# Normalisation, transposes and products ahead of three routed MLPs, as one stage each

## The diff under test

The three stretches become one stage each. In it TensorE transposes tile i and, two tiles behind, forms the products of tile i-2 from a ring of four transposed tiles. The rows are written to DRAM from that stage, and the wait for their landing moves into `dispatch_stage`. In layer 3's FFN the second normalisation factor is worked out from the first, and ScalarE scales the rows. In layer 3's attention the first norm's second pass is replaced by a factor (`r1`), its weights are multiplied into the value and gate matrices, and the gates are worked out from the logits of the first normalised tiles and the values, with constants from a few small products. The addition of X1 to H moves into the MLP stage.

```diff
         nc = kit.nc
         self.paired, self.width = paired, 2 * FULL if paired else D
+        self.saved, self.saves = nc.alloc_semaphore(name=f"{what}_saved"), 0
...
+        if route.saves:
+            @block.sync
+            def _(sp):
+                sp.wait_ge(route.saved, 16 * route.saves)
...
-            if direct is not None:
-                X, coef, both, acc = direct
-                link(v.tensor_reduce(both[:], coef[:], AX.X, ALU.add))
+            if ahead is not None:
+                ahead(link, v)
...
-                    if direct is not None and i < TN:
-                        link(v.scalar_tensor_tensor(acc[:, i, :], X[:, i, :], both[:, i:i + 1], acc[:, i, :],
-                                                    ALU.mult, ALU.add))
+                    if beside is not None and i < TN:
+                        beside(link, v, i)
...
+def front_stage(kit, route, H, stats, X1, w, bias, coef, kind, best=None, Z=None, meanwhile=None, after=(), loads=()):
...
+    RING = 4
...
+        @block.gpsimd
+        def _(pool):
+            nc.gpsimd.memset(wide[:, :, E:STREAM], 0.0).then_inc(widened, 1)
+            pool.wait_ge(*after[0])
+            nc.gpsimd.tensor_copy(wide[:, :, 0:E], w[:]).then_inc(widened, 1)
+            nc.gpsimd.iota(rank[:], pattern=[[-1, E]], base=E, channel_multiplier=0,
+                           allow_small_or_imprecise_dtypes=True).then_inc(made, 1)
+        @block.sync
+        def _(sp):
+            for arrived, to, of in loads:
+                sp.dma_start(to, of).then_inc(arrived, 16)
+            if Z is None:
+                sp.wait_ge(normed, TN)
+            else:
+                sp.wait_ge(scaled, TN)
+            rows, of = route.rows.rearrange("(p i) d -> p i d", i=TN), X1 if Z is None else Z
+            sp.dma_start(rows[:, :, 0:D], of[:]).then_inc(route.saved, 16)
+            sp.dma_start(rows[:, :, D:2 * FULL], of[:, :, FULL:D]).then_inc(route.saved, 16)
+            for sem, count in after:
+                sp.wait_ge(sem, count)
+        @block.tensor
+        def _(pe):
+            for n in range(BUSY):
+                nc.tensor.matmul(turned[1][:, 0, 0:128], kit.ident[:, 0:KP], kit.ident[:], start=True, stop=True)
+            for i in range(TN + 2):
+                if i < TN:
+                    pe.wait_ge(normed, i + 1)
+                    if i >= SLOTS:
+                        pe.wait_ge(evacuated, i - SLOTS + 1)
+                    for k in range(HALVES):
+                        ins = nc.tensor.transpose(turned[i % SLOTS][:, k, 0:TP], X1[:, i, k * KP:(k + 1) * KP], kit.ident[:])
+                    ins.then_inc(pe_done, 1)
+                b = i - 2
+                if b == 0:
+                    pe.wait_ge(widened, 2)
+                if b >= 0:
+                    pe.wait_ge(evacuated, b + 1)
+                    for k in range(HALVES):
+                        ins = nc.tensor.matmul(p_logits[:, b * E:b * E + STREAM], xT[b % RING][:, k, :], wide[:, k, :],
+                                               start=(k == 0), stop=(k == 1))
+                    ins.then_inc(product_done, 1)
+        @block.scalar
+        def _(act):
+            a_ = nc.scalar.activation
+            nc.scalar.preload_act_table(ACT.Sqrt)
+            act.wait_ge(var_ready, 1)
+            a_(std[:], var[:], ACT.Sqrt).then_inc(std_ready, 1)
+            z = 0
+            for i in range(TN):
+                if Z is not None and i == 2:
+                    act.wait_ge(more_ready, 1)
+                    a_(root[:], more[:], ACT.Sqrt).then_inc(root_ready, 1)
+                act.wait_ge(pe_done, i + 1)
+                if i >= RING:
+                    act.wait_ge(product_done, i - RING + 1)
+                a_(xT[i % RING][:], turned[i % SLOTS][:, :, 0:TP], ACT.Copy).then_inc(evacuated, 1)
+                if Z is not None and i >= 12:
+                    if z == 0:
+                        act.wait_ge(c_ready, 1)
+                    for z in range(z, min(z + 2, TN) if i < TN - 1 else TN):
+                        a_(Z[:, z, :], X1[:, z, :], ACT.Identity, scale=c[:, z:z + 1]).then_inc(scaled, 1)
+                    z += 1
+            act.wait_ge(shifted, 1)
+            a_(p[:], p[:], ACT.Exp).then_inc(exped, 1)
+        @block.vector
+        def _(dve):
...
+            refine(rstd, std, var)
+            for i in range(TN):
+                v.tensor_scalar(X1[:, i, :], H[:, i, :], mean[:, i:i + 1], rstd[:, i:i + 1], ALU.subtract,
+                                ALU.mult).then_inc(normed, 1)
+                if i == 1 and Z is not None:
+                    link(v.tensor_tensor(more[:], rstd[:], rstd[:], ALU.mult))
+                    v.tensor_scalar(more[:], more[:], -LN_EPS, 1.0 + 0.25e-6, ALU.mult, ALU.add).then_inc(more_ready, 1)
+            if Z is not None:
+                dve.wait_ge(root_ready, 1)
+                refine(c, root, more)
+                dve.sem_inc(c_ready, 1)
+            if meanwhile is not None:
+                for sem, count in after:
+                    dve.wait_ge(sem, count)
+                meanwhile(link)
+            dve.wait_ge(product_done, TN)
+            if bias is None:
+                link(v.tensor_copy(p[:], logits))
+            else:
+                link(v.tensor_tensor(p[:], logits, across(bias, 1, TN), ALU.add))
+            link(v.tensor_reduce(top[:], p[:], AX.X, ALU.max))
+            v.tensor_tensor(p[:], p[:], across(top[:], 2, E), ALU.subtract).then_inc(shifted, 1)
...
-            X1, XT = sb("x", [TP, TN, D], ctx=inner), sb("xT", [KP, HALVES, WIDTH], ctx=inner)
+            X1 = sb("x", [TP, TN, D], ctx=inner)
             best, w, b = sb("best", [TP, TN], ctx=inner), sb("w", [KP, HALVES, E], ctx=inner), sb("b", [TP, E], ctx=inner)
             arrived, loads = pending(kit, "l1f_load", [
                 (w[:], dram["L1_ffn_router_w"].rearrange("(k r) w -> r k w", k=HALVES)),
                 (b[:], dram["L1_ffn_router_b"].partition_broadcast(TP))])
-            norm_stage(kit, H, TP, dst=X1, dst_t=XT, stats=stats, after=[arrived, l2a_arrived],
-                       loads=loads + l2a_loads + ex.pending())
-            router_stage(kit, "l1f_router", [XT[:, 0, :], XT[:, 1, :]], [w[:, 0, :], w[:, 1, :]], b[:], route.picks[0], "one",
-                         best=best, save=(X1, route.rows), meanwhile=lambda link: l2a_constants(link, kit.nc.vector, l2a))
+            front_stage(kit, route, H, stats, X1, w, b[:], None, "one", best=best, after=[arrived, l2a_arrived],
+                        loads=loads + l2a_loads + ex.pending(),
+                        meanwhile=lambda link: l2a_constants(link, kit.nc.vector, l2a))
             dispatch_stage(kit, route, best=best)
...
+def l3a_front_stage(kit, route, H, stats, X, Y, vectors, after, loads):
...
+    W = DH + E
+    RING = 4
+    SPLIT = 14
...
+        c_v, c_g, c_s = con[:, 0:DH], con[:, DH:W], con[:, W:W + E]
+        c_spread = con[:, W + E:W + E + DH * E].rearrange("p (e j) -> p j e", j=E)
+        route.saves = 2
...
+        @block.sync
+        def _(sp):
+            for arrived, to, of in loads:
+                sp.dma_start(to, of).then_inc(arrived, 16)
+            sp.wait_ge(kept, SPLIT)
+            sp.wait_ge(kept_too, TN - SPLIT)
+            rows = route.rows.rearrange("(p i) d -> p i d", i=TN)
+            sp.dma_start(rows[:, :, 0:D], Y[:]).then_inc(route.saved, 16)
+            sp.dma_start(rows[:, :, D:2 * FULL], Y[:, :, FULL:D]).then_inc(route.saved, 16)
+        @block.tensor
+        def _(pe):
+            def constants():
+                pe.wait_ge(spread_ready, 1)
+                at = 0
+                for of, by, n in ((wv, gb1[:, 1, :], DH), (wg, gb2[:, 1, :], E), (wide[:, :, DH:W], None, E),
+                                  (spread[:].rearrange("r k e j -> r k (e j)"), None, DH * E)):
+                    for k in range(HALVES):
+                        rows = kit.ones[0:KP, 0:TP] if by is None else by[:, k:k + 1].broadcast_to([KP, TP])
+                        ins = nc.tensor.matmul(p_con[:, at:at + n], rows, of[:, k, :], start=(k == 0), stop=(k == 1))
+                    at += n
+                ins.then_inc(con_done, 1)
...
+            q = 0
+            for i in range(TN + 2):
+                if i < TN:
+                    pe.wait_ge(normed, i + 1)
+                    if i >= SLOTS:
+                        pe.wait_ge(evacuated, i - SLOTS + 1)
+                    for k in range(HALVES):
+                        ins = nc.tensor.transpose(turned[i % SLOTS][:, k, 0:TP], X[:, i, k * KP:(k + 1) * KP], kit.ident[:])
+                    ins.then_inc(pe_done, 1)
+                b = i - 2
+                if b == 0:
+                    pe.wait_ge(widened, 1)
+                    pe.wait_ge(weights_ready, 2 * HALVES)
+                if b >= 0:
+                    if b == PARTS[q][1]:
+                        q += 1
+                    at = (b - PARTS[q][0]) * W
```

(117 more changed lines are left out.)

125 lines of the change are left out of this document (added).

## The computation

```python
def _L1_ffn_ref(hidden_states, router_w, router_b, w1, w2, w3):
    route = jax.nn.softmax(hidden_states @ router_w + router_b, axis=2)
    max_prob = jnp.max(route, axis=2).reshape(-1, 1)
    max_ind = jnp.argmax(route, axis=2).reshape(-1)
    ...
        oe = jax.nn.silu(xe @ w1[e]) * (xe @ w2[e]) @ w3[e]
    ...

def _L3_attn_ref(x, ln1_g, ln1_b, Wq, bq, Wk, bk, Wv, bv, ln2_g, ln2_b, Wg, bg, W1, b1, W2, b2):
    ...
    k = jnp.broadcast_to(k, (b, s, H, HD))
    v = jnp.broadcast_to(v, (b, s, H, HD))
    ...
    attn = jax.nn.softmax(jnp.einsum('bshd,bsgd->bshg', q, k) * scale, axis=-1)
    out = jnp.einsum('bshg,bsgd->bshd', attn, v)
    ...
    h = _layernorm(x, ln1_g, ln1_b)
    h = _attention(h, Wq, bq, Wk, bk, Wv, bv)
    x = res + h
    res = x
    h = _layernorm(x, ln2_g, ln2_b)
    h = _moe(h, Wg, bg, W1, b1, W2, b2)
    return res + h

def _L3_ffn_ref(x, gate_w, w13, w2, norm_w):
    logits = xf.astype(jnp.float32) @ gate_w.T
    probs = jax.nn.softmax(logits, axis=-1)
    top_p, top_i = jax.lax.top_k(probs, TOP_K)
    ...
    z = 2.0 * buf
    z = z * jax.lax.rsqrt(jnp.mean(z * z, axis=-1, keepdims=True) + EPS)
    ...
h = h + _L1_ffn_ref(_layernorm(h, axis=-1), ...)
h = h + _L3_attn_ref(_layernorm(h, axis=-1), ...)
h = h + _L3_ffn_ref(_layernorm(h, axis=-1), ...)
```

## Where the time went without the edit

| what | value |
|---|---|
| median of 3 runs | 2673.54 us |
| the profiled execution's own time | 2665.11 us |
| its span | 2663.1 us |
| granted TensorE clock, mean, as a share of full speed | 0.774 |
| TensorE matmul busy | 1698.0 us (64%) |
| VectorE busy | 1482.7 us (56%) |
| ScalarE busy | 1118.8 us (42%) |
| layer 1's FFN: normalisation starts, dispatch starts | 1185.44, 1224.28 us |
| layer 3's attention: first load, dispatch starts | 1970.71, 2084.70 us |
| layer 3's FFN: normalisation starts, dispatch starts | 2280.88, 2336.18 us |
| layer 3's FFN: one MLP tile of 51 (weight issue at 2459.20, the next at 2463.80) | 4.6 us |
| l3a_bg, from issue to landing | 2.6 us |

### One profiled run, no edit

How to read it: one execution, slowest core, us unless ns; L and a number is a source line. 1 busy time by engine, 2 the same in 40 slices (tenths; PEclk the granted TensorE clock), 3 DMA queues, 4 the chain that set the end, 5 groups by cost and what they waited for, 6 DMA issues and landing times. The chain is left out here.

```text
span 2663.1 us, 36557 instructions
## 1 busy us (share of the span) xinstructions
PE 1698.0 (64%) x11814; PEld 1379.9 (52%) x11814; DVE 1482.7 (56%) x2902; ACT 1118.8 (42%) x2264; POOL 334.4 (13%) x415
## 2 busy tenths in 40 slices
PE   3688869578242776644995523233966498449993
PEld 2366748366231443524993422222753498349992
DVE  6588841521586999575235599997243300553223
ACT  5466742223254787620223288882324154102220
POOL 0000000057200000001420000000000242024430
PEclk9688869689665888856997755555986699669996
DMA  3100000235300000013651000000020253327763
GB/s 82 58 17 17 21 22 1 76 106 159 104 0 5 5 6 3 1 41 117 222 170 53 3 6 4 5 1 0 12 76 25 90 182 116 123 92 225 220 214 130
DMA packets 135522, 187.20 MB, mean 70 GB/s; under 512 B 49408, under 2 KB 110276, under 8 KB 135220
## 3 DMA queue, kind: packets, MB, share of 16 engines
q1 hardware_dynamic: 117431, 148.14, 17.9%
q0 software_dynamic: 15360, 35.05, 4.6%
q10 hardware_dynamic: 2556, 1.77, 0.3%
HBM read 148.35 MB, written 32.96 MB: 68 GB/s over the span
## 5 line engine op out<-in xcount | busy, mean ns | idle before, releaser
L950 DVE TENSOR_TENSOR 48_l3f_mlp_hidden<-48_l3f_mlp_gate,48_l3f_mlp_first 128x512 f32<-128x512 f32 x51 | 35.1, 688 | 172.3 <-ACT 48_l3f_mlp_gate L927 105.3
L2101 PE MATMUL 14_pla_line<-14_pla_low,ident 128*128 128x435 f32 x96 | 67.9, 874 | 62.0 <-ACT 14_pla_low L2149 62.0
L842 PE MATMUL 48_l3f_mlp_first<-48_l3f_mlp_xT,48_l3f_mlp_w 128*128 128x128 f32 x816 | 101.1, 278 | 0.0
L2301 PE MATMUL 30_log_int_turned<-identb,30_log_int_ratio 128*87 128x128 bf16 x272 | 32.7, 315 | 107.3 <-DVE 30_log_int_ratio L2819 107.3
L842 PEld LDWEIGHTS 48_l3f_mlp_first<-48_l3f_mlp_xT,48_l3f_mlp_w 128*128 128x128 f32 x816 | 96.9, 195 | 0.0
L1160 PE MATMUL 2_performer_p_u<-perf_proj,2_performer_yT 96*87 96x384 f32 x204 | 90.2, 590 | 9.2 <-DVE 2_performer_arg L1322 8.0
L964 DVE TENSOR_TENSOR 42_l3a_mlp_y<-42_l3a_mlp_second,l3a_experts_b_rows 128x192 f32<-128x192 f32 x29 | 10.4, 358 | 135.9 <-PE 42_l3a_mlp_second L856 115.5
L2301 PEld LDWEIGHTS 30_log_int_turned<-identb,30_log_int_ratio 128*87 128x87 bf16 x272 | 29.1, 193 | 108.9 <-DVE 30_log_int_ratio L2819 108.9
L2312 PE MATMUL 30_log_int_p_out<-l2a_vb,30_log_int_wT 87*87 87x16 bf16 x384 | 30.9, 222 | 83.3 <-ACT 30_log_int_wT L2741 83.3
L966 DVE TENSOR_SCALAR 9_l0f_mlp_y<-9_l0f_mlp_second,l0f_routing_weight 128x192 f32<-128x192 f32 x51 | 21.3, 418 | 108.1 <-DMA l0f_results<-9_l0f_mlp_y,l0f_routing_put 82.4
L206 ACT ACT_TABLE_LOAD x10 | 12.8, 1283 | 161.8 <-PEq L979 55.4
(11 more groups left out here) (911 smaller groups left out, 5263.1 us busy)
## 6 DMA issues: line engine op xcount, KB each, us to landing
48_l3f_mlp_w<-in_L_ffn_w_dram SPq DMA_DIRECT2D x51, 768.0 KB
26_l1f_mlp_w<-in_L_ffn_w_dram SPq DMA_DIRECT2D x29, 768.0 KB, 4.8
42_l3a_mlp_w<-in_L_attn_W_dram SPq DMA_DIRECT2D x29, 576.0 KB, 3.9
9_l0f_mlp_w<-in_L_ffn_down_w_dram SPq DMA_DIRECT2D x102, 96.0 KB
l3a_experts_w<-in_L_attn_W_dram SPq DMA_DIRECT2D x8, 576.0 KB, 8.4
14_pla_blocks<-l1a_qkb SPq DMA_DIRECT2D x192, 5.4 KB, 1.8
l1f_experts_w<-in_L_ffn_w_dram SPq DMA_DIRECT2D x8, 384.0 KB, 6.7
30_log_int_blocks<-l2a_qkb SPq DMA_DIRECT2D x192, 5.4 KB, 1.8
```

The source lines that it names most:

```text
L842: nc.tensor.matmul(to(t + a * PAIRS), of[:, t + a * PAIRS, :], at[:, 0, :], start=(t == 0), stop=True, skip_group_check=True)
L950: v.tensor_tensor(hidden[j % 2][:], gate[j % 2][:], first[j % 2][1][:, 0, 0:HT, :], ALU.mult).then_inc(hidden_done, 1)
L2101: nc.tensor.matmul(to_w[:, n], kit.ident[:], of_w[:, n], start=start, stop=stop)
L2301: ins = nc.tensor.transpose(turned[:, n // 8, (n % 8) * 128:(n % 8 + 1) * 128], w[:, n * NT:(n + 1) * NT], kit.identb[:])
```

## On the chip

Change in run time: -2.9%.

The kernel takes 2599.49 us, the median of four runs (2588.15 to 2606.28), against 2675.19 us for the kernel before in the same session (four runs, 2667.28 to 2696.01). The ratio is 0.9713, 95% interval 0.9677 to 0.9748: 75.7 us less by the medians. The profiled execution took 2588.15 us at a mean granted clock of 0.779.

The account below looks back on a forecast made before the run. Each barrier-ended stage was taken to last as long as its slowest engine. Savings of 55 us (layer 3's attention), 20 (layer 3's FFN) and 5 to 6 (layer 1's FFN) took 80 off 2673.5: 2594 us, range 2577 to 2612.

Parts of the forecast that it names:

- the overlap of transposes, copies and products, tile by tile: All three fronts: transposes, evacuations and products overlap tile by tile, instead of other engines idling behind each stage's slowest; 80 us in all.
- 55 us less to its dispatch: Layer 3's attention, first load to dispatch: 114 us before; dispatch was to start near 2030, 55 us less.
- VectorE's work on the parts: Layer 3's attention: from near 1996 to near 2016, addition 4.56 us, statistics 5.82, values and gates about 9.
- a tile on TensorE: Layer 3's attention: 0.35 us for transposes and 0.67 for products per tile, 22 us for 22 tiles.
- The wait for the small loads: Layer 3's attention: ScalarE waits for small loads, last issued at 1975.4, so normalised tiles begin near 1981 instead of 1974.
- 20 us less: Layer 3's FFN: products end near 2307 instead of 2327, 20 us less.
- the second normalisation and the separate products go: Layer 3's FFN: both disappear as separate work, so products end 20 us earlier.
- ScalarE's scaled rows fit beside it: Layer 3's FFN: ScalarE's scaling of rows fits beside the fused stage's other work; no time was added for it.
- 5 to 6 us less: Layer 1's FFN: VectorE's constants start at 1195 instead of 1201, making it 5 to 6 us shorter.
- VectorE's constants for the next layer end last: Layer 1's FFN: VectorE's 18 us of constants, not the products, end last.
- The feared loss in the last MLP: Last MLP: denser work costs TensorE clock, 40% on 4.6 us for 51 tiles adds 94 us; slower outcome's chance 0.02.

## Looking back

### Why the prediction was right

The forecast was 2594 us, 2577 to 2612; the kernel takes 2599.5. **The main cause is work that went (passes, stages with their ends, and copies made half tile by half tile), not that transposes and products interleave, nor that one set of transposes serves values and gates.** The three stretches ahead of the MLPs lost 76.9 us (303.7 to 226.8). With transposes and products apart again in all three, and with two sets of transposes in layer 3's attention, they took 243.8 us: 59.9 of the 76.9 us were still there. Some 9 of these 59.9 us are, by an estimate from the traces, not work that went but TensorE's clock: the products of the gates in layer 3's attention and those of layer 3's FFN took 12.2 us each at a granted clock of 1.00 in that kernel, before 14.6 and 14.8 us at 0.83 and 0.82, and its two phases of transposes ran at 0.75 and 0.99 instead of 0.50, worth about 4 us (below). The forecast gave the overlap of transposes, copies and products, tile by tile, as its reason; that is the smaller part. The passes, stages and copies that went are the larger. What was taken back singly in the changed kernel:

| taken back | its stretch, us |
|---|---|
| layer 3's FFN: second normalisation as its own stage | +14.8, of which 1.6 is a lower clock in the dispatch |
| layer 3's attention: transposes and products apart | +10.6 |
| layer 3's attention: first normalisation as its own stage, then again in the fused one | +8.0 |
| layer 3's FFN: transposes and products apart | +3.4 |
| layer 3's attention: two sets of transposes in two fused stages | +0.7 |
| layer 1's FFN: transposes and products apart | +0.05 |
| layer 3's attention: all of its old stages | +50.8 |

The 10.6 us probably hold a share of the clock too. With transposes first it stayed at 0.50 through them and averaged 0.63 in the first products, and VectorE got its constants 34.0 us after the first load instead of 23.4. With two sets of transposes and phases apart it rose within the transposes, and the constants came after 28.5 us, 6.3 later than with two interleaved sets (22.2).

**Layer 3's attention, forecast 55 us less to its dispatch: 52.0 less.** It took 114.0 us before and takes 62.0 now (1966.12 to 2028.12); 59.3 were forecast. The step that failed most is VectorE's work on the parts. It was put at 20 us, the addition and the statistics from their old durations and "about 9" for values and gates, and measured 24.0 (1989.55 to 2013.55). VectorE's operations in this stretch of the changed kernel (line, engine, operation, tiles, shapes, count; busy us, mean ns of one; idle before):

```profile
L2118 DVE BATCH_NORM_STATS2 stats<-l3a_x 128x6 f32<-128x192 f32 x22 | 6.1, 344 | 0.1
L2119 DVE TENSOR_TENSOR 34_l3a_front_prod<-34_l3a_front_val,34_l3a_front_con 128x768 f32<-128x768 f32 x2 | 3.1, 1533 | 0.0
L2116 DVE TENSOR_TENSOR l3a_x<-l3a_x,34_l3a_front_val 128x1152 f32<-128x1152 f32 x2 | 2.7, 1358 | 0.1
L2119 DVE TENSOR_TENSOR 34_l3a_front_prod<-34_l3a_front_val,34_l3a_front_con 128x640 f32<-128x640 f32 x2 | 2.6, 1286 | 0.0
L2116 DVE TENSOR_TENSOR l3a_x<-l3a_x,34_l3a_front_val 128x960 f32<-128x960 f32 x2 | 2.3, 1158 | 0.1
L2120 DVE TENSOR_REDUCE 34_l3a_front_gate<-34_l3a_front_prod 128x48 f32<-128x768 f32 x2 | 1.9, 953 | 0.1
L2120 DVE TENSOR_REDUCE 34_l3a_front_gate<-34_l3a_front_prod 128x40 f32<-128x640 f32 x2 | 1.6, 820 | 0.1
```

Gate products and their sums are 9.2 us, the values and the small additions nearly 3 more: some 12 where 9 were allowed, and addition and statistics came to 11.1 instead of 10.4 in parts. These 4 us were half made up: VectorE starts 23.4 us after the first load instead of 25.3, with a tile on TensorE at 0.765 us at full clock instead of 1.02. That the forecast came so near is in part luck of this kind. The wait for the small loads was read rightly: the tiles begin 9.8 us after the first load, 10.3 forecast. From the dispatch's start to the MLP it takes 30.1 us instead of 27.9, so that the stretch as a whole is 49.9 us shorter. The forecast had no such term. Once over 100 semaphores are in use, the kernel clears them ahead of its next stage and waits for all engines; the stretch holds one such clearing before and after, but before it lay ahead of the router (copies end at 2056.94, the next stage starts at 2059.32), now it lies behind the dispatch (2054.80 to 2057.40). So some 2 of the 52.0 us have only moved.

Of these 49.9 us, runs isolate 10.6 for interleaving, 8.0 for the double normalisation and 0.7 for the one set of transposes; the addition of X1 to H, a stage of 5.6 us before (2079.1 to 2084.7), is now done in the MLP, which kept its length (152.8 and 152.7 us). About 25 us are left that no run isolates. They lie in what the old stages did and the fused ones, one or two, do not; the traces show candidates: 44 copies a set, one for each half of a tile, that set the pace of most transposes at 0.81 us a tile, where there is now one copy a tile; statistics taken in a phase of their own (5.82 us); and stage ends, of which the part had six and now has one. The copies have the largest size. ScalarE's two sets in the kernel before:

```profile
1990.76 17.66 ACT L222 ACTIVATE l3a_xT<-36_norm_turned,l3a_gb 96x128 f32<-96x128 f32 x44 [2.58 <-PE 36_norm_turned L237]
...
2039.28 17.66 ACT L222 ACTIVATE l3a_xT<-38_norm_turned,l3a_gb 96x128 f32<-96x128 f32 x44 [2.57 <-PE 38_norm_turned L237]
```

From the first transposition to the last copy a set took 18.4 us there, at a granted clock of 0.50. With transposes first and one copy a tile it took 13.4 us at the same clock, and with two sets and phases apart 12.0 and 10.7 us at 0.75 and 0.99. So of the 37.1 us that layer 3's attention still gains with two sets and phases apart, 14.0 lie in these two phases: about 10 by the copies and 4 by the clock.

**Layer 3's FFN, forecast 20 us less: 22.3.** The forecast had the second normalisation and the separate products go. The first is the larger part: as a stage of its own it costs 13.1 us at the same clock in the dispatch, products apart cost 3.4. TensorE's products end 23.1 us after the stretch begins, forecast 26, because a tile is shorter than was assumed. That ScalarE's scaled rows fit beside it failed by 2.0 us: with the second normalisation in its own stage, the fused stage without those rows has its products 1.4 us sooner (21.8 us after the stretch begins), and VectorE waits 0.41 instead of 1.09 us for the exponential. The store of the rows holds nothing up: it is issued by 2254.2, ahead of the end of the stage at 2258.7. Some 6 us of the 22.3 are neither that stage nor interleaving, and no run isolates them; the products' clock (14.8 us at 0.82 before, 12.2 at 1.00 with phases apart) fits 2.6 of them.

**Layer 1's FFN, forecast 5 to 6 us less: 4.8.** The forecast said that VectorE's constants for the next layer end last. They do, and start 10.5 us into the stretch instead of 15.4. Undoing the interleaving cost 0.05 us there, where runs of the same code differ by up to 1.1 us. Ahead of the constants VectorE waited another 1.0 us for a load of theirs.

**The feared loss in the last MLP,** a lower clock for 94 us (its 40% came from no row), did not come: from its first weight load to the end of the program it takes 288.85 us against 288.56.

### What to carry to other kernels

Where stages are fused, count first what the fusion deletes (a pass, its statistics, a stage's end) and only then what overlaps; in this kernel, running transposes and products as two phases again cost 14 of 76.9 us. Interleaving two engines is worth what it lets the third begin earlier: 10.6 us where VectorE waited for constants, nothing where it had other work to do. Saving one engine a second set of transposes gained 0.7 us, because it paid for it with about 9 us of products and sums on the engine that then set the length. Before a difference of two stretches is put down to the edit, compare the granted clock in the stages that the edit left alone: here one of them was 1.6 us longer by its clock in three of the kernels.

### What the runs showed of the hardware

TensorE's granted clock stayed at the lower level (0.50, 1.2 GHz) through three phases of transposes in layer 3's attention, and rose where transposes and products alternated. Busy time in stretches (us; PE, PEld, DVE, ACT, POOL busy with counts; granted clock; DMA share; GB/s), first of the kernel before, two phases of transposes:

```profile
1990.00:2006.90 16.90, 13.12 (x42) 5.09 (x42) 7.87 (x22) 14.94 (x40) 0.00 (x0) 0.50 0.56 178
2038.50:2056.00 17.50, 13.65 (x44) 5.33 (x44) 6.11 (x22) 15.50 (x42) 0.00 (x0) 0.50 0.00 0
```

then of the kernel after, its interleaved tiles:

```profile
1976.40:1982.00 5.60, 5.47 (x22) 4.84 (x23) 5.57 (x21) 2.01 (x6) 0.00 (x0) 0.50 1.09 327
1982.00:1986.60 4.60, 4.60 (x38) 4.52 (x37) 2.72 (x12) 2.18 (x6) 0.00 (x0) 1.00 1.10 328
1988.40:1998.20 9.80, 9.73 (x76) 9.39 (x75) 8.31 (x17) 4.36 (x12) 0.00 (x0) 1.00 0.08 28
```

and of the kernel with transposes first (the phase of transposes, then products):

```profile
1986.00:1999.60 13.60, 11.69 (x44) 5.32 (x45) 8.32 (x32) 8.45 (x23) 0.00 (x0) 0.50 1.02 317
1999.60:2007.40 7.80, 7.79 (x36) 7.80 (x37) 0.00 (x0) 0.00 (x0) 0.00 (x0) 0.63 0.00 0
2009.20:2016.50 7.30, 7.22 (x54) 6.98 (x52) 6.46 (x14) 0.30 (x1) 0.00 (x0) 1.00 0.00 0
```

Each of these began at 0.50 after a pause of TensorE (20.61 and 14.97 us in the kernel before, 8.04 in the kernel after, in spite of 18 warming matmuls ahead of the pause). At 0.50 an interleaved tile takes 1.5 us, at 1.00 0.765. Phases of transposes are not always slow. With two stages and phases apart, the first set began at 0.50 after a pause of 7.86 us and rose midway, and the second ran at 0.99, behind warming matmuls with no such pause:

```profile
1989.10:2000.80 11.70, 10.08 (x44) 4.54 (x44) 7.41 (x29) 8.13 (x23) 0.00 (x0) 0.75 1.10 336
2025.60:2036.00 10.40, 7.36 (x46) 3.87 (x44) 5.59 (x20) 6.84 (x22) 0.00 (x0) 0.99 0.35 110
```

Why the clock rose in one first set and not in the other was not tried. The Trainium skill, "TensorE: Matmul & The Clock Gate", section "Part 1: The HAM clock gate (the "warmup" mystery)", says that the throttled clock is the default and that activity releases it; the rise from 0.50 to 1.00 under the interleaved tiles agrees, while the three phases that stayed at 0.50 to their end show no such release.

A VectorE product of 768 fp32 elements whose second operand is read in a permuted order took 1.53 us, longer than an addition of 1152 whose second operand is repeated but read in order (1.36). The Trainium skill, "VectorE: DVE Perf Modes", section "The TRN2 errata — SBUF-src ops pay a fixed extra latency per instruction", gives (N+151)/0.96 ns for an fp32 addition, which is 1.36 us for 1152, as measured, and 0.96 us for 768; for the product the measurement decides. Which part of the operand's reading costs the difference was not tried.
